# Second pair of broadcast loads issued from ScalarE's queue instead of SyncE's

## The chip, the cores and the metric

The kernel runs on one core of one Trainium2 chip. A core has TensorE (PE), VectorE (DVE), ScalarE (ACT), GpSimd (POOL) and SyncE (SP), each with its own queue of instructions, which it takes in order; they meet only at semaphores. SP computes nothing here, it issues DMAs. The metric is device time in microseconds: the median of three runs before the change is 1626.63 us (1626.59 to 1627.37).

## The reference, cut to what matters

One Mamba-2 style mixer over 4 sequences of 256 tokens and 512 channels, followed by a gated feed-forward layer; a layer norm follows each. The part around the change is the scan inside the mixer:

```
zxbcdt = hidden @ in_proj_w.T                      # gate, x, B, C, dt; x has 128 heads of 64
xBC    = silu(causal conv of 4 taps (xBC) + bias)
A_cum  = cumsum of A * softplus(dt + dt_bias)      # for each head along time
L[i,j] = exp(A_cum[i] - A_cum[j]) for i >= j, else 0
Y      = ((C B^T) * L) @ (x * dt)  + D * x
y      = groupnorm(Y * silu(gate)) * norm_w @ out_proj_w.T
```

The kernel takes the scan in chunks of 64 tokens, but builds for each sequence all the pairs (i, j) with i at or after j, so no state is carried: `L` over 256 tokens is the exp of a difference of running sums.

## The kernel before, in words

The 8192 inner channels are 64 blocks (index `k`) of 128 channels, that is two heads each. 8 blocks make a norm group (index `g`). Blocks run inside a group; at a group's end a burst of 192 matmuls multiplies the group's y by the output weights. Everything is software-pipelined by hand: the order on each engine is the order of the code.

For one block, TensorE does four projection units of 12 matmuls (j = 0, 1 the two token halves of x, j = 2, 3 those of the gate; `project`, seen as L1380), each 128x128 by 512 columns into one of the two banks of the PSUM tensor `ip`. Between units 1 and 2 stands the scan of the block before in 64 small matmuls (`scan`, L1503); between units 2 and 3 or behind them 8 transposes (`turn`, L1483).

ScalarE does for each block, in this order (function `one` under `@block.scalar`):

- the last exps of block k: `decay(k, 2, heads=(1,))` and `decay(k, 3)`, L674. A `decay` reads the broadcast running sums `cum_i`, subtracts the row's own sum by the bias, and writes the exp to PSUM tensor `df`. There are 8 such units `u` a block, two activations each; each increments the semaphore `exp_done`. Unit `u` waits until VectorE has finished unit u-2 (`m_done`), since `df` has two banks.
- `x_tap0(k+1, 0)`, L602: the first tap of the convolution for the token half 0, out of `ip`, into `xc`. It frees nothing by itself: VectorE adds three more taps (L935), and the last of them frees the bank for unit 2 of TensorE.
- `split_hi`, L585: the rounded part of the next input weights; the scaling of the output weights, L703; `x_tap0(k+1, 1)`, L602; two tanh, L607; the rounding of the output weights, L711; two tanh of the gate, L651; and between them the exps of units 0 to 4 of block k+1.

VectorE does the taps (L935), x times D (L1039), the SiLU of x (L996), the masked product of exp and scores `m_sb` (`score`, L1032), the gate (L1002) and x times dt (L1009).

`cum_i` is filled by DMA. Its second index `q` is the pair of sequences: `cum_i[:, 0]` serves units 0 to 3, `cum_i[:, 1]` units 4 to 7. For one pair four DMAs, each of which broadcasts two rows of `cum_scratch` in HBM over 32 partitions, 160 KB each (`load_cum`, L323). The tensor has one buffer for each pair, so block k+1's rows can be loaded only behind block k's exps of the same pair: SP waits for `exp_done` at `k*8 + 4` and then at `k*8 + 8`. In SP's queue a block is: the output weights (L316), four DMAs for pair 0, four for pair 1, the input weights of block k+3 (`load_in`, L291).

Of the kernel before, what the change touches and what calls it, by code (L numbers as in the profile page):

```python
# [35 lines left out]
Q = P // 2  # L36
NCH = L // Q
PAIR = 2
SC = 5 * Q
# [6 lines left out]
STAIR = 32  # L46


def piece(c):

    v = 0 if c in (0, 3) else 1
    n = L - c * Q
    o = 0 if c < 2 else SC - n
    return v, slice(o, o + n)
# [7 lines left out]
def build(nc, hid_t, hid_n, dt_pack, bc_pack, in_pack, out_pack, gu_pack, down_pack, ffn_scale,  # L62
          down_scale, causal, ident_in, out):
    g_scratch = nc.dram_tensor("g_scratch", [NG, P, 2 * PAIR * SC], F32).ap()
    cum_scratch = nc.dram_tensor("cum_scratch", [NH, BATCH, 2, 2 * SC], F32).ap()

    with ExitStack() as ctx:
# [3 lines left out]
        def sem(name):  # L71
            return ctx.enter_context(nc.semaphore(name))
# [39 lines left out]
        with ExitStack() as mixer:  # L112
            def mixer_sb(name, shape):
                return mixer.enter_context(nc.sbuf_tensor(name, shape, F32))
# [3 lines left out]
            cum_i = mixer_sb("cum_i", [P, 2, 2, 2, SC])  # L118
# [46 lines left out]
        cum_in = [sem("cum_in0"), sem("cum_in1")]  # L165
# [13 lines left out]
        exp_done, m_done, scan_go, diag_done = sem("exp_done"), sem("m_done"), sem("scan_go"), sem("diag_done")  # L179
# [31 lines left out]
        def r(ap):  # L211

            return ap.bitcast(F32R)
# [53 lines left out]
        def _(sp):  # L267
# [21 lines left out]
            def load_in(k, par):  # L289
                raw_free(k + 9)  # L290
                sp.dma_start(w_raw[:, par, 0:1029], in_pack[k]).then_inc(raw_in[par], 16)  # L291
# [21 lines left out]
            def load_out(k, par):  # L313
                sp.wait_ge(y_free, k * 2)
                sp.wait_ge(wo_lo_done, k * 2)
                sp.dma_start(wo_raw[:, par, :], out_pack[k]).then_inc(wo_in[par], 16)  # L316

            def load_cum(k, q):
                rows = cum_scratch.rearrange("(k h) s r c -> k s r h c", h=2)[k]
                for b in range(PAIR):  # L320
                    for stair in range(2):
                        p = b * Q + stair * STAIR
                        sp.dma_start(cum_i[p:p + STAIR, q, :, :, :].rearrange("p h v c -> p h (v c)"),  # L323
                                     rows[q * PAIR + b, stair].unsqueeze(0).broadcast_to([STAIR, 2, 2 * SC])).then_inc(cum_in[q], 16)

            sp.wait_ge(stair_done, 1)
            for c in range(NCH):
                v, cols = piece(c)
# [5 lines left out]
            for stair in range(2):  # L334
                for c in range(NCH):
                    v, cols = piece(c)
# [8 lines left out]

            def one(k, par, ahead=2):
                load_out(k + 1, 1 - par)
                for q in range(2):
                    sp.wait_ge(exp_done, k * 8 + 4 * (q + 1))
                    load_cum(k + 1, q)  # L350
                if ahead >= 2:
                    load_in(k + 3, par)

            with group_loop(sp) as g:
                with sp.Fori(0, GB // 2) as pair:
                    for par in range(2):
                        one(g * GB + pair * 2 + par, par)
                for par in range(2):
                    sp.wait_ge(g_stored[par], 16 * NG // 2)
                sp.wait_ge(m_done, (g + 1) * (8 * GB) + 2)  # L360
                sp.dma_start(g_sb[:, :, :], g_scratch[g + 1]).then_inc(g_in, 16)
            with sp.Fori(0, GB // 2 - 2) as pair:
                for par in range(2):
                    one(pair * 2 + (par + (NG - 1) * GB), par)
            one(NBLK - 4, 0)
            one(NBLK - 3, 1, ahead=1)
            one(NBLK - 2, 0, ahead=1)
# [199 lines left out]
        def _(act):  # L567
# [14 lines left out]
            def split_hi(s, par):  # L582
                act.wait_ge(raw_in[par], (s - par) * 8 + 16)
                act.wait_ge(ip_done, (s - 2) * 4 + 2)
                act.copy(r(w_hi[:, par, :]), w_raw[:, par, 0:1024]).then_inc(w_hi_done, 1)  # L585
# [63 lines left out]
            def gate_tanh(k, q, par):  # L649
                act.wait_ge(ip_done, k * 4 + (37 + q))  # L650
                act.activation(g_act[:, par, q * HALF:(q + 1) * HALF], ip[:, q, :], ACT.Tanh,  # L651
                               scale=0.5).then_inc(gtanh_done, 1)

            def x_tap0(k, q, par):
                act.wait_ge(silu_done, k * 2 + 2)
                tap0(k * 4 + (34 + q), None, ip[:, q, :], q, 0, 1 - par)

            def x_tanh(k, q, par):
                tanh(k * 4 + (34 + q), q, x_act[:, par, q * HALF:(q + 1) * HALF])
# [5 lines left out]
            def decay(k, v, heads=(0, 1)):  # L665

                q, half = v // 2, v % 2
                act.wait_ge(cum_in[q], k * 64 + 64)
                for h in heads:
                    u, head = 2 * v + h, bass.ds(k * 2 + h, 1)  # L670
                    act.wait_ge(m_done, k * 8 + (u + 1))
                    for c in ((0, 3), (1, 2))[half]:
                        _, cols = piece(c)
                        last = act.activation(df[:, u % 2, cols], cum_i[:, q, h, half, cols], ACT.Exp,  # L674
                                              bias=neg_cum_j[:, 4 * q + c, head])
                    last.then_inc(exp_done, 1)

            def y_hi(g, c, pos=None):

                t, b0 = chunk_tile(c)  # L680
                pos = c if pos is None else pos
                act.wait_ge(y_mul, g * (2 * GB) + (2 * (b0 + 4) + FIRST - (1 if t < TT // 2 else 0)))
                act.wait_ge(yt_used if pos % 2 == 0 else out_done, g * TT + (pos // 2 + 1))
                act.copy(r(yt_hi[:, pos % 2, :, :]), y_sb[:, b0:b0 + 4, t * P:(t + 1) * P]).then_inc(yhi_done, 1)  # L684

            def one(k, par, kk, g, ahead=2, last=False):
                nxt = 1 - par
                if ahead:
                    decay(k, 2, heads=(1,))
                    decay(k, 3)  # L690
                if ahead == 1:
                    y_hi(g, 0, pos=0)
                if ahead:
                    act.wait_ge(prm_done, k + 11)
                    x_tap0(k + 1, 0, nxt)
                if last and ahead:
                    y_hi(g, 0)
                if ahead == 1:
                    y_hi(g, 2, pos=1)
                if ahead == 2:  # L700
                    split_hi(k + 11, nxt)
                act.wait_ge(wo_in[par], (k - par) * 8 + 16)
                act.activation(wo_raw[:, par, 0:HID], wo_raw[:, par, 0:HID], ACT.Copy,  # L703
                               scale=wo_raw[:, par, HID:HID + 1]).then_inc(wo_scaled, 1)
                if ahead:
                    act.wait_ge(y_mul, k * 2 + 1)
                    x_tap0(k + 1, 1, nxt)
                    x_tanh(k + 1, 0, nxt)
                act.wait_ge(wo_scaled, k + 1)
                act.wait_ge(out_done, g * TT + 1)  # L710
                act.copy(r(wo_hi[:, bass.ds(kk, 1), :]), wo_raw[:, par, 0:HID].unsqueeze(1)).then_inc(wo_hi_done, 1)  # L711
                if ahead:
                    decay(k + 1, 0, heads=(0,))
                    x_tanh(k + 1, 1, nxt)
                    decay(k + 1, 0, heads=(1,))
                    gate_tanh(k + 1, 0, nxt)
                    if not last:
                        decay(k + 1, 1)
                        decay(k + 1, 2, heads=(0,))
                    if ahead == 1:  # L720
                        decay(k + 1, 2, heads=(1,))
                        decay(k + 1, 3)
                    gate_tanh(k + 1, 1, nxt)
                if last and ahead:
                    y_hi(g, 1)
                    square(g, 0)
                elif last:
                    y_hi(g, 1, pos=2)
                    square(g, 0)
                    y_hi(g, 3, pos=3)  # L730

            def square(g, t):
                act.wait_ge(red_done, g * TT + (t + 1))
                act.wait_ge(y_mul, (g + 1) * (2 * GB) + (FIRST - (1 if t < TT // 2 else 0)))
                act.activation(sq[:, :, :], y_sb[:, :, t * P:(t + 1) * P], ACT.Square).then_inc(sq_done, 1)  # L735
# [64 lines left out]
            with group_loop(act) as g:  # L800
                with act.Fori(0, GB // 2 - 1) as pair:
                    for par in range(2):
                        one(g * GB + pair * 2 + par, par, pair * 2 + par, g)
                one(g * GB + (GB - 2), 0, GB - 2, g)
                one(g * GB + (GB - 1), 1, GB - 1, g, last=True)
                burst(g)
# [928 lines left out]
```

## Time and profile before

| | |
|---|---|
| median of the runs | 1626.63 us |
| profiled execution, its own time | 1627.79 us |
| span in its trace | 1626.0 us |
| granted clock of TensorE | 0.999 of full |
| busy: PE, DVE, ACT, POOL | 99%, 81%, 62%, 33% |
| DMAs that fill `cum_i` | 512 of 160 KB, median 3.1 us from issue to landing |

The profile is of one execution. Its page gives the busy share of each engine over the whole span; the timelines give the start and the length of each instruction, with neighbours of one kind merged, and in square brackets how long the engine stood idle before it and what ended that. A matmul of 512 columns is shown with 0.39 to 0.40 us, but they overlap and start every 0.23 us.

### The profile page before, as it was taken

To read this page: it belongs to the slowest core of one execution; us is meant where nothing else is said; L and a number is where in the kernel's file an instruction comes from. 1 tells how busy PE (TensorE), PEld (TensorE's weight loads), DVE (VectorE), ACT (ScalarE), POOL (GpSimd) and SP (SyncE) were. 2 spreads that over 40 slices of the span, in tenths; PEclk is the share of its full clock that TensorE was granted. 3 is DMA by queue.
4 is the path that set the end of the run, shared out by engine and by line. 5 is a ranking of instruction groups with operands and counts; after the bars stand their busy time and mean duration, and the time that the engine had idled before them with its cause. 6 is when DMAs were issued, how large, how long until landed. Compare 5 with 4: busy or idle time off the path is not lost.

```text
span 1626.0 us, 36141 instructions
## 1 busy us (share of the span) xinstructions
PE 1612.7 (99%) x10808; PEld 1284.8 (79%) x10808; DVE 1317.4 (81%) x2034; ACT 1000.6 (62%) x2021; POOL 544.2 (33%) x483
## 2 busy tenths in 40 slices
PE   9999999999999999999999999999999999999998
PEld 6777878787887788778877887788778877777876
DVE  5878887788778877887788778877888788887755
ACT  6557775577557755775577557754775477545421
POOL 3364342244224421442143214422342143325410
PEclk9999999999999999999999999999999999999999
DMA  5247552255325522553155315621552155012101
GB/s 177 83 153 192 147 138 76 72 135 139 84 64 139 142 85 58 137 145 90 51 140 149 85 49 141 155 76 50 149 155 74 48 155 129 27 46 72 65 27 39
DMA packets 75843, 168.13 MB, mean 103 GB/s; under 512 B 15392, under 2 KB 18080, under 8 KB 75680
## 3 DMA queue, kind: packets, MB, share of 16 engines
q1 hardware_dynamic: 75664, 167.05, 37.5%
q10 hardware_dynamic: 144, 0.66, 0.1%
q8 instruction: 17, 0.28, 0.1%
q14 instruction: 18, 0.15, 0.0%
HBM read 157.70 MB, written 9.96 MB: 103 GB/s over the span
## 4 chain that ended last, share of the span: by engine, by line
PE 89%; DVE 4%; POOL 1%; issue 1%; ACT 1%; SPq 1%; DMA 1%; DVEq 0%; ACTq 0%; POOLq 0%
PE ip L1380 44%; PE ip L1566 21%; PE yp L1503 9%; PE ip L1671 3%; PE tr L1483 3%; PE yp L1380 2%; PE df L1608 2%; PE tr L1608 1%; PE yp L1608 1%; PE ip L1608 1%; DVE xc L935 1%; PE yp L1538 1%; DVE red L1102 1%; DVE m_sb L1032 0%; SPq L338 0%
## 5 line engine op out<-in xcount | busy, mean ns | idle before, releaser
L1380 PE MATMUL ip<-x_hi,w_hi 128*128 128x512 f32 x1116 | 453.8, 407 | 2.1 <-DVE xc L935 1.1
L1380 PE MATMUL ip<-x_lo,w_hi 128*128 128x512 f32 x1116 | 442.4, 396 | 0.0
L1380 PE MATMUL ip<-x_hi,w_lo 128*128 128x512 f32 x1116 | 441.8, 396 | 0.0
L674 ACT ACTIVATE df<-cum_i,neg_cum_j 128x256 f32<-128x256 f32 (+3 forms) x1024 | 354.0, 385 | 85.0 <-DVE m_sb L1032 76.0
L935 DVE SCALAR_TENSOR_TENSOR xc<-ip,prm,xc 128x510 f32<-128x510 f32 (+2 forms) x432 | 321.8, 746 | 62.7 <-ACT xc L602 52.1
L1032 DVE SCALAR_TENSOR_TENSOR m_sb<-df,g_sb 128x320 f32<-128x320 f32 x512 | 242.6, 486 | 45.5 <-ACT df L674 35.4
L423 POOL TENSOR_TENSOR w_lo<-w_raw,w_hi 128x1024 fp32r<-128x1024 f32 x71 | 156.1, 2199 | 368.4 <-ACT w_hi L585 368.4
L1380 PEld LDWEIGHTS ip<-x_hi,w_hi 128*128 128x128 f32 x1116 | 210.1, 188 | 59.5 <-issue 12.5
L1380 PEld LDWEIGHTS ip<-x_hi,w_lo 128*128 128x128 f32 x1116 | 210.1, 188 | 50.8
L1380 PEld LDWEIGHTS ip<-x_lo,w_hi 128*128 128x128 f32 x1116 | 210.4, 189 | 45.5
L503 POOL TENSOR_TENSOR work<-work 128x512 f32 (+1 forms) x128 | 162.8, 1294 | 175.5 <-DVE work L1039 175.5
L1566 PE MATMUL ip<-wo_hi,yt_hi 128*128 128x512 f32 x512 | 202.8, 404 | 0.9 <-DVE yt_lo L1047 0.7
L1566 PE MATMUL ip<-wo_hi,yt_lo 128*128 128x512 f32 x512 | 199.0, 396 | 0.0
L1566 PE MATMUL ip<-wo_lo,yt_hi 128*128 128x512 f32 x512 | 198.9, 396 | 0.0
L684 ACT CAST yt_hi<-work 128x512 fp32r<-128x512 f32 x128 | 79.3, 619 | 180.1 <-PE ip L1566 177.4
L602 ACT ACTIVATE xc<-ip,prm 128x512 f32<-128x512 f32 x144 | 112.0, 777 | 79.8 <-PE ip L1380 79.7
L1503 PE MATMUL yp<-m_sb,xs 64*64 64x256 f32 (+3 forms) x4096 | 154.8, 300 | 0.4 <-DVE m_sb L1032 0.4
L1503 PEld LDWEIGHTS yp<-m_sb,xs 64*64 64x64 f32 x4096 | 120.4, 133 | 42.5 <-issue 23.8
L1102 DVE TENSOR_REDUCE red<-sq 128x128 f32<-128x1024 f32 x64 | 127.8, 1998 | 9.3 <-ACT sq L735 9.3
L493 POOL TENSOR_TENSOR inv<-ms,neg_half 128x2 f32<-128x2 f32 (+1 forms) x36 | 35.0, 973 | 293.5 <-DVE ms L1107 293.5
L651 ACT ACTIVATE work<-ip 128x512 f32<-128x512 f32 x128 | 75.2, 587 | 72.6 <-PE ip L1380 72.5
L1566 PEld LDWEIGHTS ip<-wo_hi,yt_lo 128*128 128x128 f32 x512 | 96.5, 188 | 23.5
(237 smaller groups left out, 2249.3 us busy)
## 6 DMA issues: line engine op xcount, KB each, us to landing
cum_i<-cum_scratch SPq DMA_DIRECT2D x512, 160.0 KB, 3.1
w_raw<-in_pack SPq DMA_DIRECT2D x64, 514.5 KB, 4.0
wo_raw<-out_pack SPq DMA_DIRECT2D x64, 257.0 KB, 2.7
w_raw<-gu_pack SPq DMA_DIRECT2D x11, 512.0 KB, 3.6
g_sb<-g_scratch SPq DMA_DIRECT2D x8, 640.0 KB, 5.4
g_scratch<-work SPq DMA_DIRECT2D x7, 640.0 KB, 3.2
w_raw<-bc_pack SPq DMA_DIRECT2D x7, 517.0 KB, 4.1
wo_raw<-down_pack SPq DMA_DIRECT2D x11, 256.0 KB, 2.7
```

The costliest lines, as they stand in the source:

```text
L423: pool.tensor_tensor(r(w_lo[:, par, 0:cols]), w_raw[:, par, 0:cols], w_hi[:, par, 0:cols], ALU.subtract).then_inc(w_lo_done, 1)
L503: pool.tensor_tensor(y_sb[:, bass.ds(kk, 1), o], x_act[:, par, o].unsqueeze(1), g_act[:, par, o].unsqueeze(1), ALU.mult).then_inc(y_mul, 1)
L602: act.activation(xq(buf), bank.rearrange("p (b t) -> p b t", b=PAIR), ACT.Identity, bias=prm[:, par, col + 4:col + 5], scale=prm[:, par, c ...
L674: last = act.activation(df[:, u % 2, cols], cum_i[:, q, h, half, cols], ACT.Exp, bias=neg_cum_j[:, 4 * q + c, head])
L684: act.copy(r(yt_hi[:, pos % 2, :, :]), y_sb[:, b0:b0 + 4, t * P:(t + 1) * P]).then_inc(yhi_done, 1)
L935: dve.scalar_tensor_tensor(o[:, :, s:], i[:, :, :L - s], prm[:, par, col + 3 - s:col + 4 - s], o[:, :, s:], ALU.mult, ALU.add).then_inc(co ...
L1032: dve.scalar_tensor_tensor(m_sb[:, u, :], df[:, u % 2, 0:SC], 1.0, g_sb[:, b, :], ALU.min, ALU.mult).then_inc(m_done, 1)
L1102: dve.tensor_reduce(red[:, t % 2, :], sq[:, :, :].rearrange("p k t -> p t k"), AX.X, ALU.add).then_inc(red_done, 1)
L1380: last = pe.matmul(bank, r(w[:, par, at:at + P]), r(x), start=(n == 0), stop=(n == 3 * KC - 1))
L1503: last = pe.matmul(yp[h * HD:(h + 1) * HD, p, q * L + c * Q:(q + 1) * L], xs[rows, par, 4 * q + c, h * HD:(h + 1) * HD], m_sb[rows, 2 * b ...
L1566: last = pe.matmul(ip[:, t % 2, :], r(y[:, pos % 2, i, :]), r(w[:, b0 + i, :]), start=(c % 2 == 0 and (i, n) == (0, 0)), stop=(c % 2 == 1 ...
L1608: last = pe.matmul(fold_bank(n, to), r(a[:, c * P:(c + 1) * P]), r(b(c)), start=(start and i == 0), stop=(i == 5), skip_group_check=True)
```

## The change

SP's `one` waits only for the first four exp units of a block and issues only pair 0's four DMAs, and goes on to the input weights. ScalarE waits, behind its own last exp of block k, for `exp_done` at `k*8 + 8` and issues the four DMAs of pair 1 for block k+1 from its own queue; the first `x_tap0` of the block stands behind them.

```diff
@@ sync, one(k, par, ahead=2)
                 load_out(k + 1, 1 - par)
-                for q in range(2):
-                    sp.wait_ge(exp_done, k * 8 + 4 * (q + 1))
-                    load_cum(k + 1, q)
+                sp.wait_ge(exp_done, k * 8 + 4)
+                load_cum(k + 1, 0)
                 if ahead >= 2:
                     load_in(k + 3, par)
@@ scalar
+            def load_second_cum(k):
+                rows = cum_scratch.rearrange("(k h) s r c -> k s r h c", h=2)[k]
+                for b in range(PAIR):
+                    for stair in range(2):
+                        p = b * Q + stair * STAIR
+                        act.dma_start(cum_i[p:p + STAIR, 1, :, :, :].rearrange("p h v c -> p h (v c)"),
+                                      rows[PAIR + b, stair].unsqueeze(0).broadcast_to([STAIR, 2, 2 * SC])).then_inc(cum_in[1], 16)
+
             def one(k, par, kk, g, ahead=2, last=False):
                 nxt = 1 - par
                 if ahead:
                     decay(k, 2, heads=(1,))
                     decay(k, 3)
+                    act.wait_ge(exp_done, k * 8 + 8)
+                    load_second_cum(k + 1)
```

On ScalarE, in the first block of the group loop, the exps of units 6 and 7 and what follows them stood before like this (ISA and REGISTER_ALU are the waits and address computations):

```order
L671 REGISTER_ALU
L674 ISA [waits m_done]
L674 ACTIVATE df<-cum_i,neg_cum_j 128x192
L674 ISA
L674 ACTIVATE df<-cum_i,neg_cum_j 128x128
L694 REGISTER_ALU
```

and stand now like this:

```order
L673 ACTIVATE df<-cum_i,neg_cum_j 128x128
L690 ISA [waits exp_done]
L690 DMA cum_i<-cum_scratch 32x2x640
L690 ISA
L690 DMA cum_i<-cum_scratch 32x2x640
L690 ISA
L690 DMA cum_i<-cum_scratch 32x2x640
L690 ISA
L690 DMA cum_i<-cum_scratch 32x2x640
L703 REGISTER_ALU
L654 ISA [waits prm_done]
L598 ISA [waits silu_done]
```

Four DMAs and a wait for ScalarE's own exps have come between the last exp (L674 before, L673 now) and the `x_tap0` behind L598. On SP the same stretch of the group loop is now, from the wait for pair 0's exps on:

```order
L323 ISA [waits exp_done]
L323 DMA cum_i<-cum_scratch 32x2x640
L323 ISA
L323 DMA cum_i<-cum_scratch 32x2x640
L323 ISA
L323 DMA cum_i<-cum_scratch 32x2x640
L323 ISA
L323 DMA cum_i<-cum_scratch 32x2x640
L282 REGISTER_ALU
L291 ISA [waits prm_done,w_lo_done]
L291 DMA w_raw<-in_pack 128x1029
```

The second wait for `exp_done` and four DMAs are gone from between the last L323 and the load of the input weights.

## Rows read from the trace of the kernel before

**Rows 1.** The page, its part 1: busy time of each engine.

```profile
PE 1612.7 (99%) x10808; PEld 1284.8 (79%) x10808; DVE 1317.4 (81%) x2034; ACT 1000.6 (62%) x2021; POOL 544.2 (33%) x483
```

**Rows 2.** Timeline of ScalarE, one block inside a group; start us, us, instruction.

```profile
705.00 2.07 ACT L674 ACTIVATE df<-cum_i,neg_cum_j 128x256 f32<-128x256 f32 x6
707.76 0.78 ACT L602 ACTIVATE xc<-ip,prm 128x512 f32<-128x512 f32 x1 [0.69 <-PE ip L1380]
708.44 1.04 ACT L585 CAST w_hi<-w_raw 128x1024 fp32r<-128x1024 f32 x1
...
710.57 0.78 ACT L602 ACTIVATE xc<-ip,prm 128x512 f32<-128x512 f32 x1 [0.47 <-PE ip L1380]
...
713.72 0.63 ACT L607 ACTIVATE work<-xc 128x512 f32<-128x512 f32 x1 [0.73 <-DVE xc L935]
...
715.91 0.60 ACT L651 ACTIVATE work<-ip 128x512 f32<-128x512 f32 x1 [0.95 <-PE ip L1380]
716.87 0.71 ACT L674 ACTIVATE df<-cum_i,neg_cum_j 128x192 f32<-128x192 f32 x2 [0.37 <-DVE m_sb L1032]
717.87 1.35 ACT L674 ACTIVATE df<-cum_i,neg_cum_j 128x192 f32<-128x192 f32 x4 [0.28 <-DVE m_sb L1032]
...
722.40 0.78 ACT L602 ACTIVATE xc<-ip,prm 128x512 f32<-128x512 f32 x1 [0.68 <-PE ip L1380]
```

**Rows 3.** Timeline of TensorE in the same block: scan, then unit 2.

```profile
710.46 2.41 PE L1503 MATMUL yp<-m_sb,xs 64*64 64x256 f32 x64
712.80 0.50 PE L1380 MATMUL ip<-x_hi,w_hi 128*128 128x512 f32 x1
```

**Rows 4.** Timeline of SP, same block: pair 1's four issues (first, last), input weights.

```profile
707.23 0.32 SPq L323 DMA_DIRECT2D cum_i<-cum_scratch  x1
...
708.73 0.32 SPq L323 DMA_DIRECT2D cum_i<-cum_scratch  x1
...
709.36 0.35 SPq L291 DMA_DIRECT2D w_raw<-in_pack  x1
```

**Rows 5.** Timeline of ScalarE after a late entry into the last group.

```profile
1307.14 0.71 ACT L674 ACTIVATE df<-cum_i,neg_cum_j 128x192 f32<-128x192 f32 x2 [3.15 <-issue]
1307.79 0.76 ACT L602 ACTIVATE xc<-ip,prm 128x512 f32<-128x512 f32 x1
...
1319.07 2.07 ACT L674 ACTIVATE df<-cum_i,neg_cum_j 128x256 f32<-128x256 f32 x6
1321.09 0.76 ACT L602 ACTIVATE xc<-ip,prm 128x512 f32<-128x512 f32 x1
```

**Rows 6.** Timeline of TensorE at the same place.

```profile
1310.95 0.50 PE L1380 MATMUL ip<-x_hi,w_hi 128*128 128x512 f32 x1 [1.09 <-DVE xc L935]
```

**Rows 7.** Timeline of ScalarE at a group's first block, and its next block.

```profile
797.03 0.71 ACT L674 ACTIVATE df<-cum_i,neg_cum_j 128x192 f32<-128x192 f32 x2 [5.20 <-DVE m_sb L1032]
798.40 0.78 ACT L602 ACTIVATE xc<-ip,prm 128x512 f32<-128x512 f32 x1 [0.66 <-PE ip L1380]
...
813.05 0.78 ACT L602 ACTIVATE xc<-ip,prm 128x512 f32<-128x512 f32 x1 [0.69 <-PE ip L1380]
```

**Rows 8.** Timeline of ScalarE at the first block of all, with its one DMA.

```profile
140.40 0.39 ACTq L799 DMA_DIRECT2D g_scratch<-work  x1
141.93 2.08 ACT L674 ACTIVATE df<-cum_i,neg_cum_j 128x256 f32<-128x256 f32 x6 [1.93 <-issue]
143.96 0.76 ACT L602 ACTIVATE xc<-ip,prm 128x512 f32<-128x512 f32 x1
```

**Rows 9.** Timeline of TensorE there: unit 2 of that block.

```profile
147.86 0.50 PE L1380 MATMUL ip<-x_hi,w_hi 128*128 128x512 f32 x1
```

**Rows 10.** What waited for `cum_i`, by tile; and its DMAs, from issue to landing.

```profile
  ACT L674: 2.1, 1
...
DMA to landing us min/median/max: 2.5/3.1/5.3
```

**Rows 11.** Busy time by stretch, SP alone: us, length, granted clock, DMA share, GB/s.

```profile
707.00:711.00 4.00, 1.00 0.97 223
```

## The prediction

> **What bounds the kernel now.** I read the page's busy shares first: TensorE is busy 1612.7 us of a span of 1626.0, every other engine at most 81% [rows 1]. So a change gains only what TensorE idles, 13 us over everything, and costs what it makes TensorE wait. The second view is ScalarE's timeline over one block [rows 2], the engine that gets new work. One block is from one `x_tap0` (L602) to the next: 722.40 - 707.76 = 14.64 us; another is 813.05 - 798.40 = 14.65 [rows 7]. The reader is to see that ScalarE waits six times in it, 0.69 + 0.47 + 0.73 + 0.95 + 0.37 + 0.28 = 3.49 us (0.69 is the wait ahead of the block's first row). Three of these waits are ended by TensorE, three by VectorE: ScalarE is inside a ring. The third view is SP's timeline [rows 4], which shows what the moved work costs an issuer, and the fourth two rare places where the ring ran without TensorE holding it back [rows 5, 6, 8].
>
> **What is removed.** From SP: one wait and four issues a block. SP computes nothing, and nothing shows that anyone waits for it: for `cum_i` one wait of 2.1 us, the first of all [rows 10]. The input weights, issued at 709.36 [rows 4], would go right behind pair 0's loads, about 3 us earlier. They are for a block three further on, so I count that as nothing. When pair 1's DMAs start is nearly the same: SP's first went 0.16 us behind the exps' end (exps end at 705.00 + 2.07 = 707.07 [rows 2], first issue 707.23 [rows 4]), and ScalarE waits for the same count. The last is issued at 708.73 and lands within 5.3 us at most [rows 10], by 714.0; the rows are first needed by the third of the four activations of 717.87 [rows 2], at about 718.5. That is 4.5 us of cover.
>
> **What is added.** ScalarE now does between its last exp and `x_tap0`: the wait for its own exps, 0.16 us; four issues, 707.23 to 708.73 + 0.32 = 709.05, that is 1.82 us with 0.50 from one to the next; then the step from an issue to an activation. For that last step I have bounds only. Below: nothing. Above: SP needed 709.36 - 709.05 = 0.31 us to its next issue [rows 4]. The one DMA that ScalarE issues in this trace is followed by 141.93 - 140.40 - 0.39 = 1.14 us, but a loop is entered there [rows 8]. I take 0.2. The sum is T = 0.16 + 1.82 + 0.2 = 2.18 us from the end of the exps to `x_tap0`. Today the least is -0.05: the exps of 1319.07 end at 1321.14 and `x_tap0` starts at 1321.09 [rows 5].
>
> The bounds of T: the issues could cost only their own 0.32 without the gaps, and the last step nothing: 0.16 + 1.28 = 1.44. Or ScalarE issues as slowly as its one DMA, 0.39 instead of 0.32 [rows 8, 4], and the pitch grows alike, 0.50 x 0.39 / 0.32 = 0.61: 0.16 + 3 x 0.61 + 0.39 + 0.31 = 2.69. I take 2.18, which goes by the nearest rows, four DMAs of just this shape.
>
> Here the Trainium skill is to be weighed. The rows show 0.32 us for an issue, 0.50 from one to the next [rows 4]. "DMA: Bandwidth & Descriptors", section "Issuing engines are not separate DMA queues", says that issuing from several engines only saves the time on the sequencer, which is usually small beside the transfer. Against 3.1 us to landing it is small here too; by that rule alone one would add nothing, and stay at 1626.6. "Perfetto Trace Analysis", section "DMA Instruction — HWDGE (DVE, Sync)", says that the issuing sequencer is held until the reported end, which speaks against a move onto an engine that computes; counted with the reported times alone it gives the low end above, 1.44 in place of 2.18, and the small sum that goes with it. The measured pitch of 0.50 decides for the larger one.
>
> **Is there room for 2.18 us?** Two different questions. (a) Once: how late may `x_tap0` be before TensorE waits? `x_tap0` goes to three taps on VectorE, and the last frees the bank for unit 2. Where that ring limits, unit 2 starts 1310.95 - 1307.79 = 3.16 us behind `x_tap0`, with TensorE idle for 1.09 [rows 5, 6]. In the normal block unit 2 starts 712.80 - 707.76 = 5.04 behind it, right after the scan [rows 3]. So `x_tap0` has 1.88 us of room. (b) Each block again: how long does the ring take when nothing of TensorE holds it? From `x_tap0` over taps, tanh, SiLU of x, `m_sb`, exps, to the next `x_tap0`. Rows 5 show it, 1321.09 - 1307.79 = 13.30 us, with ScalarE late and catching up. That is 1.35 us under TensorE's 14.65. Idle ScalarE time of 3.49 us is no measure: most of it is waiting for VectorE inside the ring, and stays when the ring shifts.
>
> The ring with the change: 13.30 + 0.05 + 2.18 = 15.53 us. It exceeds 14.65 by s = 0.88 us. So VectorE and ScalarE fall behind TensorE by 0.88 us each block, until the 1.88 us of room are used up, and from then on TensorE waits 0.88 us each block ahead of unit 2.
>
> **The sum.** A group: at its first block the exps end at 797.03 + 0.71 = 797.74, `x_tap0` comes at 799.92 instead of 798.40 [rows 7], so 1.52 of the 1.88 are used at once. Seven more blocks add 7 x 0.88 = 6.16. TensorE loses 1.52 + 6.16 - 1.88 = 5.80 us in the group. The burst behind it lets the ring catch up: ScalarE idles 5.20 us at its end [rows 7], so each group begins afresh. Six middle groups: 34.8. First group: exps end at 141.93 + 2.08 = 144.01 [rows 8], `x_tap0` 146.19, unit 2 at 146.19 + 3.16 = 149.35 instead of 147.86 [rows 9]: 1.49, and with no room left 6.16: 7.65. Last group: six further blocks, 5.28, and the pause of 3.15 us on ScalarE [rows 5], of which TensorE felt only 1.09 [rows 6], counts in full: 1.52 + 5.28 - 1.88 + 3.15 - 1.09 = 6.98. Together 34.8 + 7.65 + 6.98 = 49.4 us.
>
> The span becomes 1626.0 + 49.4 = 1675.4. The profiled execution itself took 1627.79, 1.2 above the median of the runs, 1626.63; on the median's scale the forecast is 1626.6 + 49.4 = 1676 us, 3% slower.
>
> With T at its low end, 1.44, s is 0.14 and the middle groups lose nothing (0.78 + 0.98 is under 1.88); first group 0.75 + 0.98 and last 0.78 + 0.84 - 1.88 + 2.06 = 1.8, in all 3.5: 1630. With T at 2.69, s is 1.39: 9.88 for a middle group, 59.3 for six, 2.00 + 9.73 for the first, 2.03 + 8.34 - 1.88 + 2.06 = 10.6 for the last: 81.6, so 1708.
>
> **Rivals.**
>
> 1. Hidden after all. ScalarE waits 3.49 us a block, and 2.18 is less. For it: the plain share, 62% busy [rows 1]. Against it: the 13.30 of rows 5. It holds if T is under 1.30, when the ring fits into 14.65; T's low end of 1.44 just misses that. Time 1626.6, at most a us or two more at first and last group. 8%.
>
> 2. Not slower but faster. The place is SP's queue: the input weights, held back behind pair 1's wait, land about 3 us earlier, and SP's other loads go sooner. It decides if some load is late today. The only wait for `cum_i` is the 2.1 of rows 10, which lies before the loop. If all of that and more like the 1.09 of rows 6 came back: 1626.6 - 3.2 = 1623.4. It needs rival 1's small T as well. 3%.
>
> 3. Issues on ScalarE's queue cost double. For it: the DMA engines are 97% busy in the stretch in which they fall [rows 11], and a second queue then asks for them. Against it: SP issued in just that stretch at 0.32 us each. With a pitch of 1.0 T is 0.16 + 3 x 1.0 + 0.64 + 0.2 = 4.0, s = 2.70, a middle group loses 3.34 + 18.9 - 1.88 = 20.4, six 122, first and last 22.2 and 19.7: 1626.6 + 164 = 1791. 5%.
>
> **How the numbers follow.** 84% to the ring forecast with T between its bounds, 8, 3 and 5% to the rivals. The range: T = 1.8 gives s = 0.50 and 6 x 2.76 + 4.6 + 4.3 = 25.5 us, 1652; T = 2.55 gives s = 1.25 and 6 x 8.76 + 10.6 + 9.6 = 72.8, 1699. Between them I hold four fifths of all, rounded to 1650 and 1700; the ends of T at 1630 and 1708 and the rivals share the rest. A difference of under 0.2% can't be told from none here. Slower 0.89, same 0.07, faster 0.04.
>
> **What would show it.** Right: four DMA rows on ScalarE's queue between L673 and L601, 1.8 us long, and 2.2 us from the exps' end to `x_tap0`; TensorE's waits for VectorE's taps (L935 now) grow from one of 1.1 us to some 55, of 0.9 each; first blocks of a group wait little or not at all; pitch 15.5 instead of 14.65 from the second or third block on; the burst as long as before. Wrong: the pitch stays 14.65 (rival 1), or the issues on ScalarE's queue have another length than SP's (rival 3 if twice as long), or exps wait for DMAs, which no step here expects.

## The result and the profile after

The changed kernel takes 1687.34 us (median of 4 runs, 1686.22 to 1687.90) against 1627.00 us for the kernel before beside it: a ratio of 1.0368, 95% interval 1.0355 to 1.038. That is 60.3 us slower; 1676 was forecast. The profiled span is 1684.4 us, 58.4 longer than before.

The page answers [rows 1] with:

```profile
PE 1618.5 (96%) x10808; PEld 1285.7 (76%) x10808; DVE 1314.5 (78%) x2034; ACT 997.1 (59%) x2021; POOL 542.8 (32%) x483
...
L1389 PE MATMUL ip<-x_hi,w_hi 128*128 128x512 f32 x1116 | 454.3, 407 | 54.6 <-DVE xc L944 53.0
```

On the page before the change the second of these rows was:

```profile
L1380 PE MATMUL ip<-x_hi,w_hi 128*128 128x512 f32 x1116 | 453.8, 407 | 2.1 <-DVE xc L935 1.1
```

Every engine does the same work and is busy for a smaller share. The row is the projection (L1389, L1380 before): TensorE stood idle for 54.6 us ahead of it, 53.0 of them until VectorE's taps had freed the bank. The view of who waited for whom says how often:

```profile
PE ip L1389 <- DVE xc L944: 53.0, 56, 3.1
```

56 waits, the longest 3.1 us; before there was one, of 1.1. And the chain of work that ended last, followed back from the last instruction, has these shares by engine, before and now:

```profile
PE 89%; DVE 4%; POOL 1%; issue 1%; ACT 1%; SPq 1%; DMA 1%; DVEq 0%; ACTq 0%; POOLq 0%
...
PE 56%; DVE 16%; ACT 12%; issue 8%; ACTq 5%; POOL 1%; SPq 1%; DMA 1%; DVEq 0%; POOLq 0%
```

One block on ScalarE, which answers [rows 2] (L601 is the old L602, L673 the old L674):

```profile
719.99 0.78 ACT L601 ACTIVATE xc<-ip,prm 128x512 f32<-128x512 f32 x1 [2.24 <-PE ip L1389]
...
728.52 0.72 ACT L673 ACTIVATE df<-cum_i,neg_cum_j 128x192 f32<-128x192 f32 x2 [1.40 <-DVE m_sb L1041]
729.52 1.35 ACT L673 ACTIVATE df<-cum_i,neg_cum_j 128x192 f32<-128x192 f32 x4 [0.28 <-DVE m_sb L1041]
730.81 0.58 ACT L650 ACTIVATE work<-ip 128x512 f32<-128x512 f32 x1
731.29 2.07 ACT L673 ACTIVATE df<-cum_i,neg_cum_j 128x256 f32<-128x256 f32 x6
733.54 1.78 ACTq L690 DMA_DIRECT2D cum_i<-cum_scratch  x4
735.59 0.78 ACT L601 ACTIVATE xc<-ip,prm 128x512 f32<-128x512 f32 x1 [2.23 <-PE ip L1389]
```

The exps end at 731.29 + 2.07 = 733.36, the first issue comes at 733.54, the fourth ends at 735.32, and `x_tap0` starts at 735.59: T = 0.18 + 1.78 + 0.27 = 2.23 us. The releaser in the brackets, TensorE, is the last one that a semaphore shows; its unit had long been done, and what filled these 2.23 us is ScalarE's own wait and issues. T is the name for this time, from the end of the exps to `x_tap0`. The pitch, from one `x_tap0` to the next block's, is 735.59 - 719.99 = 15.60 us. VectorE's and TensorE's side, the latter answering [rows 3]:

```profile
720.80 4.53 DVE L944 SCALAR_TENSOR_TENSOR xc<-ip,prm,xc 128x510 f32<-128x510 f32 x6 [1.91 <-ACT xc L601]
...
725.25 0.74 DVE L1048 SCALAR_TENSOR_TENSOR work<-work,wo_raw,yp 128x512 f32<-128x512 f32 x1
726.03 1.29 DVE L1005 SCALAR_TENSOR_TENSOR work<-work,xc 128x512 f32<-128x512 f32 x2
727.25 0.74 DVE L1048 SCALAR_TENSOR_TENSOR work<-work,wo_raw,yp 128x512 f32<-128x512 f32 x1
727.90 0.48 DVE L1041 SCALAR_TENSOR_TENSOR m_sb<-df,g_sb 128x320 f32<-128x320 f32 x1
```

```profile
719.79 2.41 PE L1512 MATMUL yp<-m_sb,xs 64*64 64x256 f32 x64
723.17 0.50 PE L1389 MATMUL ip<-x_hi,w_hi 128*128 128x512 f32 x1 [0.96 <-DVE xc L944]
```

VectorE idles 1.91 us until `x_tap0`, then runs six taps, two `y_skip`, the SiLU and the first `m_sb` almost without a gap. TensorE's unit 2 starts 723.17 - 719.99 = 3.18 us behind `x_tap0`, after a wait of 0.96.

The data are not late. On the page the DMAs of ScalarE's queue take longer to land, 4.4 us in the middle against 3.1:

```profile
cum_i<-cum_scratch SPq DMA_DIRECT2D x260, 160.0 KB, 3.1
cum_i<-cum_scratch ACTq DMA_DIRECT2D x252, 160.0 KB, 4.4
```

and in the view of this tile the slowest of all takes 7.6 us, and the exps have waited for a DMA once, for 1.5 us:

```profile
  ACT L673: 1.5, 1
...
DMA to landing us min/median/max: 2.5/3.4/7.6
```

The four issues ahead of the `x_tap0` of 719.99 are over by 719.72 (717.93 + 1.79 in the same timeline); even with 7.6 us the rows are there at 727.3, and the first exp that reads them is the third of the four of 729.52, at about 730.2.

### The profile page after: what moved, and what is told of

Same layout as the page of the kernel before. It is cut to its first block, busy times and chain, and to the rows that moved or that the text cites. A ratio compares the mean times of both kernels' runs of the same rounds, so it can differ in the third digit from the quotient of the medians.

```text
span 1684.4 us, 36099 instructions
## 1 busy us (share of the span) xinstructions
PE 1618.5 (96%) x10808; PEld 1285.7 (76%) x10808; DVE 1314.5 (78%) x2034; ACT 997.1 (59%) x2021; POOL 542.8 (32%) x483
## 4 chain that ended last, share of the span: by engine, by line
PE 56%; DVE 16%; ACT 12%; issue 8%; ACTq 5%; POOL 1%; SPq 1%; DMA 1%; DVEq 0%; POOLq 0%
PE ip L1389 21%; PE ip L1575 20%; DVE xc L944 9%; ACT df L673 4%; ACTq L690 4%; PE ip L1680 3%; DVE m_sb L1041 3%; ACT xc L601 3%; PE yp L1389 2%; ACT w_hi L584 2%; PE df L1617 2%; PE tr L1492 2%; PE tr L1617 1%; PE yp L1617 1%; DVE work L1005 1%
## 5 line engine op out<-in xcount | busy, mean ns | idle before, releaser
L1389 PE MATMUL ip<-x_hi,w_hi 128*128 128x512 f32 x1116 | 454.3, 407 | 54.6 <-DVE xc L944 53.0
L1389 PE MATMUL ip<-x_lo,w_hi 128*128 128x512 f32 x1116 | 443.0, 397 | 0.0
L1389 PE MATMUL ip<-x_hi,w_lo 128*128 128x512 f32 x1116 | 442.5, 397 | 0.0
L673 ACT ACTIVATE df<-cum_i,neg_cum_j 128x256 f32<-128x256 f32 (+3 forms) x1024 | 353.7, 384 | 134.9 <-DVE m_sb L1041 129.2
L944 DVE SCALAR_TENSOR_TENSOR xc<-ip,prm,xc 128x510 f32<-128x510 f32 (+2 forms) x432 | 317.3, 746 | 139.2 <-ACT xc L601 128.9
L1389 PEld LDWEIGHTS ip<-x_hi,w_hi 128*128 128x128 f32 x1116 | 210.5, 189 | 116.1 <-DVE xc L944 66.6
L1389 PEld LDWEIGHTS ip<-x_hi,w_lo 128*128 128x128 f32 x1116 | 210.5, 189 | 51.0
L1389 PEld LDWEIGHTS ip<-x_lo,w_hi 128*128 128x128 f32 x1116 | 210.7, 189 | 45.3
L601 ACT ACTIVATE xc<-ip,prm 128x512 f32<-128x512 f32 x144 | 111.1, 771 | 159.3 <-PE ip L1389 122.0
L1575 PEld LDWEIGHTS ip<-wo_hi,yt_hi 128*128 128x128 f32 x512 | 95.8, 188 | 24.4 <-DVE yt_lo L1056 1.1
```

The lines of the kernel that those rows point to most:

```text
L601: act.activation(xq(buf), bank.rearrange("p (b t) -> p b t", b=PAIR), ACT.Identity, bias=prm[:, par, col + 4:col + 5], scale=prm[:, par, c ...
L944: dve.scalar_tensor_tensor(o[:, :, s:], i[:, :, :L - s], prm[:, par, col + 3 - s:col + 4 - s], o[:, :, s:], ALU.mult, ALU.add).then_inc(co ...
L1389: last = pe.matmul(bank, r(w[:, par, at:at + P]), r(x), start=(n == 0), stop=(n == 3 * KC - 1))
L1575: last = pe.matmul(ip[:, t % 2, :], r(y[:, pos % 2, i, :]), r(w[:, b0 + i, :]), start=(c % 2 == 0 and (i, n) == (0, 0)), stop=(c % 2 == 1 ...
```

## The experiments

The theory: ScalarE and VectorE form a ring from one `x_tap0` to the next, 13.35 us + T long. TensorE needs 14.65. What the ring exceeds that by is paid each block, once 1.86 us of room (5.04 - 3.18, the distance from `x_tap0` to unit 2 without and with a wait) are used up. Rivals: the wait for ScalarE's own exps, the transfers on a second queue, the weights' load that goes earlier, and a price for each issue wherever it stands. All ratios are against the kernel before on the same chip, beside which it took 1627.1 to 1627.6 us.

**e1, the wait alone.**

```diff
                     act.wait_ge(exp_done, k * 8 + 8)
-                    load_second_cum(k + 1)
@@ sync: as before the change
```

> ScalarE keeps the new wait for its own exps, SP issues all eight DMAs as before the change. Ring theory (the loss is what stands between the last exp and x_tap0, T, beyond the 1.3 us that the ring of ScalarE and VectorE has under TensorE's 14.65 us a block): T falls from 2.23 us to about 0.3, the ring is about 13.6 us, TensorE never waits, 1627 to 1629 us. Rival, that waiting for its own exps is what costs (it drains the engine): most of the 60 us stay, above 1650 us.

Measured 1628.00 us, ratio 1.0003 (0.9993 to 1.0012). The wait alone costs nothing that can be told. Its trace holds a second reading of the ring, at the place of [rows 5], where ScalarE again came late and TensorE did not hold it:

```profile
1308.00 0.78 ACT L602 ACTIVATE xc<-ip,prm 128x512 f32<-128x512 f32 x1 [0.28 <-ACT df L674]
...
1321.66 0.78 ACT L602 ACTIVATE xc<-ip,prm 128x512 f32<-128x512 f32 x1 [0.29 <-ACT df L674]
```

The wait is worth T = 0.29 here, and the ring took 1321.66 - 1308.00 = 13.66 us, for 13.35 + 0.29 = 13.64.

**e4, the weights' load alone** (against the kernel before, its loop over q written out).

```diff
                 sp.wait_ge(exp_done, k * 8 + 4)
                 load_cum(k + 1, 0)
+                if ahead >= 2:
+                    load_in(k + 3, par)
                 sp.wait_ge(exp_done, k * 8 + 8)
                 load_cum(k + 1, 1)
-                if ahead >= 2:
-                    load_in(k + 3, par)
```

> All DMAs stay on SP; only the load of the input weights goes ahead of the wait for pair 1's exps, as the change also does. Ring theory: no difference, 1627 us. Rival, that the weights, now in front of pair 1's rows, hold these back (the queue of ScalarE had 4.4 us from issue to landing after the change, SP's 3.1): slower by 5 us or more.

Measured 1627.40 us, ratio 0.9999 (0.9989 to 1.0008): neither gain nor loss.

**e2 and e3, two and three issues on ScalarE, the rest on SP** (n is 2 or 3).

```diff
@@ sync, one
                 sp.wait_ge(exp_done, k * 8 + 4)
                 load_cum(k + 1, 0)
+                sp.wait_ge(exp_done, k * 8 + 8)
+                load_cum(k + 1, 1, first=n)
@@ scalar, load_second_cum, and the counterpart in load_cum
                     for stair in range(2):
+                        if 2 * b + stair >= n:
+                            continue
```

> ScalarE issues two of the four DMAs of pair 1, SP the other two. Ring theory: T = 0.18 + 0.49 + 0.32 + 0.27 = 1.26 us, the ring 13.35 + 1.26 = 14.6 us just fits into 14.65, so almost nothing is lost: 1627 to 1631 us. Rival, a cost for each issue or each byte on the second queue (60 us / 252 issues): half of the loss stays, 1657 us.

> ScalarE issues three of the four. Ring theory: T = 1.75, the ring 15.1 us, s = 0.45 to 0.5 a block; a middle group loses 1.1 + 3.3 - 1.9 = 2.5 to 2.8 us, first and last 4.3 and 4.1: about +25, 1652 us. Rival, proportional cost: 1672 us.

Two issues: 1629.50 us, ratio 1.0010 (1.0000 to 1.0019). Three: 1659.31 us, 1.0194 (1.0177 to 1.0211). Four: 1687.34. So two issues cost 2 us, the third 30, the fourth 28. That is a threshold and no price per issue or byte. It is easy to miss how near two issues are to it. The starts of `x_tap0` at a group's first block, at its last, and at the next group's first, with two issues:

```profile
635.72 0.78 ACT L605 ACTIVATE xc<-ip,prm 128x512 f32<-128x512 f32 x1 [1.33 <-PE ip L1395]
...
738.81 0.78 ACT L605 ACTIVATE xc<-ip,prm 128x512 f32<-128x512 f32 x1 [1.33 <-issue]
...
799.58 0.78 ACT L605 ACTIVATE xc<-ip,prm 128x512 f32<-128x512 f32 x1 [1.33 <-PE ip L1395]
```

and with three:

```profile
647.93 0.78 ACT L605 ACTIVATE xc<-ip,prm 128x512 f32<-128x512 f32 x1 [1.83 <-issue]
...
754.53 0.78 ACT L605 ACTIVATE xc<-ip,prm 128x512 f32<-128x512 f32 x1 [1.82 <-issue]
...
815.24 0.78 ACT L605 ACTIVATE xc<-ip,prm 128x512 f32<-128x512 f32 x1 [1.83 <-issue]
```

With two the pitch is (738.81 - 635.72) / 7 = 14.73 us, already 0.08 over TensorE's, but the first block (1.33 - 0.66, see the table) and the seven further ones (7 x 0.08) use up only 1.2 of the 1.86 us of room, and the burst gives it back: a group takes 799.58 - 635.72 = 163.86 us, and before it took 163.87. With three the pitch is 15.23, and the group takes 167.31. e3 missed its number, 1652, by 7 us: the idle time shown ahead of `x_tap0` is 1.82, not 1.75, and the pitch has 0.06 more than 13.35 + T.

**e5, the issues without the transfers.**

```diff
@@ scalar; sync as before the change
+            def junk(k):
+                act.wait_ge(junk_in, k * 64 + 64)
+                for i in range(4):
+                    act.dma_start(junk_sb[0:STAIR, i, :, :],
+                                  cum_scratch[0:2, 0, 0, 0:8].unsqueeze(0).broadcast_to([STAIR, 2, 8])).then_inc(junk_in, 16)
...
                     act.wait_ge(exp_done, k * 8 + 8)
-                    load_second_cum(k + 1)
+                    junk(k)
```

`junk(k)` needs four such DMAs before it, so this kernel and the next also issue four ahead of the loop over the groups.

> SP loads everything as before the change; ScalarE waits for its exps and issues at the same place four DMAs of 32 x 2 x 8 numbers (2 KB instead of 160) whose data nobody uses. Ring theory: only the issuing counts, so the loss stays, 1680 to 1687 us, if the small ones take as long to issue. Rival, that transfers of the second queue compete with SP's or arrive late: the loss is gone, 1627 to 1635 us.

Measured 1683.19 us, ratio 1.0343 (1.0326 to 1.0361): 55.6 of the 60.3 us are back with 2 KB instead of 160 KB in each DMA and SP's loads as before.

```profile
732.49 2.07 ACT L677 ACTIVATE df<-cum_i,neg_cum_j 128x256 f32<-128x256 f32 x6
734.59 1.76 ACTq L692 DMA_DIRECT2D junk_sb<-cum_scratch  x4
736.63 0.78 ACT L605 ACTIVATE xc<-ip,prm 128x512 f32<-128x512 f32 x1 [2.07 <-issue]
```

Four issues take 1.76 us here and 1.78 with the real rows: the length of an issue does not come from the bytes. T is 2.07 instead of 2.23, since the first issue starts 0.03 us behind the exps and not 0.18. Seven times 0.16 is 1.1 us a group, and the fourth group takes 1.0 less than with the change. Over the whole kernel the two runs differ by 4.1 us, and that has more parts: behind the four additional issues the loop's first `x_tap0` comes 2.3 us later than with the change, and the pause at the entry to the last group, which costs the change 3.6 us (see below), is only 2.83 - 2.07 = 0.8 here:

```profile
1339.01 0.78 ACT L605 ACTIVATE xc<-ip,prm 128x512 f32<-128x512 f32 x1 [2.83 <-issue]
```

**e6, the same small DMAs at another place.** The call `junk(k)` stands behind `gate_tanh(k + 1, 0, nxt)`, without the wait for exps.

> The same four small DMAs, without a wait for exps, behind gate_tanh(k+1, 0), where ScalarE waits 1.40 us for VectorE when the ring runs free. The issues overlap the tanh (0.58) and the gap: 2.05 against 1.97 us, the ring grows by about 0.1 to 13.4 us. Ring theory: nothing lost, 1627 to 1630 us. Rival, that an issue on ScalarE costs wherever it stands: 1680 us.

Measured 1630.13 us, ratio 1.0016 (1.0007 to 1.0026): 2.6 us in place of 55.6 for the same four issues a block, and a hair above the expected 1630.

```profile
717.30 0.60 ACT L654 ACTIVATE work<-ip 128x512 f32<-128x512 f32 x1 [0.95 <-PE ip L1394]
717.31 1.76 ACTq L692 DMA_DIRECT2D junk_sb<-cum_scratch  x4
719.28 2.09 ACT L677 ACTIVATE df<-cum_i,neg_cum_j 128x192 f32<-128x192 f32 x6 [1.38 <-DMA junk_sb<-cum_scratch]
```

The issues start 0.01 us behind the start of the tanh: the queue issues while the datapath still works, and the next activation starts 0.21 us behind the end of the last issue. The exp behind them starts 719.28 - 717.30 = 1.98 us behind the start of the tanh, where it was 0.96 before [rows 2], so only part of the issues lies under the tanh and the old wait of 0.37. The other 1.0 us delays the exps, and the two waits that followed, 0.28 for VectorE and 0.68 for TensorE, are gone from the trace: they took it up. The groups are as long as before (163.89 us for the fourth). So the 2.3 us by which the span is longer are lost elsewhere, 1.6 of them ahead of the loop's first `x_tap0`, behind the four additional issues:

```profile
140.33 2.50 ACTq L812 DMA_DIRECT2D junk_sb<-cum_scratch  x4
```

**e7, the real DMAs behind `x_tap0` instead of ahead of it.**

```diff
                     decay(k, 3)
-                    act.wait_ge(exp_done, k * 8 + 8)
-                    load_second_cum(k + 1)
@@
                     x_tap0(k + 1, 0, nxt)
+                    act.wait_ge(exp_done, k * 8 + 8)
+                    load_second_cum(k + 1)
```

> As the change, but the wait and the four DMAs stand behind x_tap0(k+1, 0) instead of ahead of it. Unit 2 of TensorE is no longer held back by them. Ring theory: the sequencer issues while the activation runs, the next activation comes 1.6 us later than without, the ring is 14.9 to 15.0 us, s = 0.3; a middle group loses 7 x 0.3 - 0.7 = 1.5, first and last some 2 and 4: about +14, 1641 us (with no overlap s = 0.7 and +38, 1665). Rival, that only the delay of x_tap0 and of unit 2 behind it counts: 1627 us.

Measured 1642.96 us, ratio 1.0096 (1.0079 to 1.0113). Moving the wait and the four DMAs past one activation takes away three quarters of the loss, but not all of it, as the rival had it.

```profile
728.75 0.76 ACT L601 ACTIVATE xc<-ip,prm 128x512 f32<-128x512 f32 x1
728.97 1.78 ACTq L690 DMA_DIRECT2D cum_i<-cum_scratch  x4
730.96 1.04 ACT L584 CAST w_hi<-w_raw 128x1024 fp32r<-128x1024 f32 x1 [1.46 <-PE ip L1389]
...
732.54 0.76 ACT L601 ACTIVATE xc<-ip,prm 128x512 f32<-128x512 f32 x1
...
743.60 0.76 ACT L601 ACTIVATE xc<-ip,prm 128x512 f32<-128x512 f32 x1
```

The pitch is 743.60 - 728.75 = 14.85, and a middle group loses 1.4 us, for the 1.5 expected. The second `x_tap0` comes 3.79 us behind the first instead of 2.24, and VectorE, done with its first three taps, idles 1.16 us ahead of the next three, which followed without a gap in the change. The waits of TensorE for these taps that the profile lists are down from 53.0 to 3.9 us; where TensorE loses the rest of the 15 us was not traced.

**e8, a ring that I meant to shorten.** The change as it is, with `scale_out` (L712) and `round_out` (L720) behind `gate_tanh(k + 1, 0, nxt)`.

> The change as it is, with the scaling and the rounding of the output weights (0.63 + 0.51 us) moved from between the x_tap0s and the exps to behind gate_tanh(k+1, 0), into the gap of 1.40 us. Same work on every engine. Ring theory: the ring falls from 15.6 to about 14.5 us, under 14.65; only first and last group lose, 1630 to 1637 us. Rival, that ScalarE simply lacks time or that the DMAs cost: 1680 us or more.

Measured 1687.42 us, ratio 1.0372 (1.0355 to 1.0389). No effect at all, against the expectation of 1630 to 1637; the mean pitch is 15.64, as with the change. Taken alone it spoke for the rival. The trace says what was wrong:

```profile
736.59 0.78 ACT L601 ACTIVATE xc<-ip,prm 128x512 f32<-128x512 f32 x1 [2.23 <-PE ip L1401]
737.27 1.03 ACT L584 CAST w_hi<-w_raw 128x1024 fp32r<-128x1024 f32 x1
738.20 0.78 ACT L601 ACTIVATE xc<-ip,prm 128x512 f32<-128x512 f32 x1
739.75 0.63 ACT L606 ACTIVATE work<-xc 128x512 f32<-128x512 f32 x1 [0.76 <-DVE xc L956]
```

The second `x_tap0` did come earlier, 1.61 us behind the first instead of 2.24. But VectorE was still in its first three taps, and the next tanh waits for these (0.76 us where it was 0.15). Between `x_tap0` and the exps the ring goes over VectorE, and ScalarE's activations there have cover. So the next two runs shortened what VectorE does.

**e9 and e10, the ring shortened on VectorE.** Both keep all four DMAs ahead of `x_tap0`. e9 moves only `y_skip`, e10 also the gate.

```diff
-                y_skip(k, 1, par)
                 if ahead:
                         score(k + 1, 0, 0)
-                        gate(k + 1, 0, nxt)     # e10 only
                         score(k + 1, 0, 1)
+                        gate(k + 1, 0, nxt)     # e10 only
                         score(k + 1, 1, 0)
+                        y_skip(k, 1, par)
```

(in the blocks inside a group; a group's last block and the last blocks of all keep their order)

> e8 left the pitch at 15.6 us because its two activations were not on the ring: VectorE's six taps run without a gap (4.53 us) behind x_tap0, so the ring goes over VectorE there. Here the change as it is, with one VectorE instruction that does lie on the ring, the second y_skip (0.65 us, between the SiLU of x and the first m_sb), moved behind m_sb of unit 2, where VectorE idles 0.48 us for an exp. Ring theory: the ring falls from 15.6 to about 15.0 us, s = 0.3 to 0.35, a middle group loses 1.6 + 7 x 0.33 - 1.9 = 2.0, first and last 3.5 and 6: about +22, 1650 us. Rival, that the loss is on ScalarE's side alone (its time or its queue): no change, 1687 us.

> As e9, and the gate of token half 0 (0.60 us on VectorE) moved behind the m_sb of unit 1, which the exp of unit 3 waits for. Ring theory: the ring is about 14.7 us, near TensorE's 14.65; a middle group loses nothing to 0.3 us, first and last 2 and 4: 1631 to 1638 us, with all four DMAs still on ScalarE ahead of x_tap0. Rival as for e9: 1687 us.

e9: 1653.26 us, ratio 1.0158 (1.0143 to 1.0174). e10: 1641.56 us, 1.0091 (1.0075 to 1.0106). With e10 `x_tap0` stands, at a group's first and last block and the next group's first, at

```profile
639.77 0.78 ACT L601 ACTIVATE xc<-ip,prm 128x512 f32<-128x512 f32 x1 [2.24 <-issue]
...
743.26 0.78 ACT L601 ACTIVATE xc<-ip,prm 128x512 f32<-128x512 f32 x1 [2.37 <-issue]
...
804.40 0.78 ACT L601 ACTIVATE xc<-ip,prm 128x512 f32<-128x512 f32 x1 [2.24 <-issue]
```

T is still 2.24 or more, so nothing was taken off ScalarE's queue; the pitch is (743.26 - 639.77) / 7 = 14.78. Three quarters of the loss vanish by moving two instructions of an engine that the change does not touch. The span of the profiled execution is still 12.6 us above that of the kernel before. Only 0.76 x 6 = 4.6 of them are in the middle groups, 3.5 are the pause at the entry to the last group, and the rest lies in the first and the last; that is why e10 came out above its 1638. e9 is 3 us above its 1650 for the same reason: its middle groups lose 2.1 us each, for the 2.0 expected.

**e11, the same order in the kernel before.**

> The kernel before the change with e10's order on VectorE. TensorE is the bound there, and the ring's room of 1.3 us only grows to about 2.2: 1627 us, at best 1 us faster at the first and last group, where ScalarE comes late. Rival, that VectorE's order also costs time in the kernel before: faster by more than 0.2%.

Measured 1627.01 us, ratio 1.0000 (0.9991 to 1.0009). Where TensorE is the bound, a shorter ring is worth nothing.

**The runs in one table.** T is the idle time ahead of `x_tap0`; pitch the mean of seven blocks in the fourth group; "worked out" is (T - 0.66) + 7 x (pitch - 14.65) - 1.86, not below zero; "measured" is the group's length, from its first `x_tap0` to that of the next group, less the 163.87 us of the kernel before. 0.66 is what `x_tap0` waited for TensorE at a group's first block before [rows 7].

| | T | 13.35 + T | pitch | loss worked out | measured | median, us |
|---|---|---|---|---|---|---|
| two issues (e2) | 1.33 | 14.68 | 14.73 | 0 | 0.0 | 1629.5 |
| three (e3) | 1.82 | 15.17 | 15.23 | 3.4 | 3.4 | 1659.3 |
| four small (e5) | 2.07 | 15.42 | 15.52 | 5.7 | 5.8 | 1683.2 |
| the change | 2.24 | 15.59 | 15.64 | 6.6 | 6.7 | 1687.3 |
| e9, ring less one y_skip | 2.24 | - | 14.99 | 2.1 | 2.1 | 1653.3 |
| e10, less the gate too | 2.24 | - | 14.78 | 0.6 | 0.8 | 1641.6 |

The columns "13.35 + T" and "pitch" hold the ring's length as taken from [rows 5] against the measured one, within 0.1 us. The worked-out loss uses the measured pitch, so it tests the room and the first block, not the ring's length.

## Why the prediction was right, and where it was off

- **TensorE bounds, a gain is impossible, a wait on its bank is what can cost.** Held: e1, e4 and e11 are at 1627 to 1628, and 53.0 of the 58.4 us of the span are one kind of wait.
- **T.** 2.18 forecast, 2.23 measured: 0.18 + 1.78 + 0.27 for 0.16 + 1.82 + 0.20. Right within 0.05. SP's rows were a sound price for ScalarE's issues; ScalarE's one DMA with 0.39 would have been a worse one. The step from the last issue to the activation had only bounds, 0 and 0.31; that the 0.20 picked between them came near 0.27 was a choice, not a reading.
- **The ring of 13.30 us from the one place where ScalarE came late.** Held; e1 showed the same ring again (13.66 us with T = 0.29), and e2 and e3 show the threshold on both sides. The surplus s came out at 0.99 instead of 0.88: 0.05 from T, about 0.04 from three of the seven blocks, whose pitch is 15.68 to 15.70 and not 15.60 (704.31 to 719.99, for one), and 0.02 left over. In two of the three the same six exps take 2.14 or 2.15 us instead of 2.07:

```profile
715.61 2.14 ACT L673 ACTIVATE df<-cum_i,neg_cum_j 128x256 f32<-128x256 f32 x6
```

The kernel before has that too, at the same two blocks of a group, but there the wait for TensorE covered it:

```profile
690.35 2.15 ACT L674 ACTIVATE df<-cum_i,neg_cum_j 128x256 f32<-128x256 f32 x6
```

- **The room of 1.88 us.** 1.86.
- **A middle group.** 5.80 forecast, 6.74 measured. This is the term that was too small: 7 x 0.11 = 0.8 of the missing 0.94 is the surplus, 0.08 the later first block and the smaller room, and 0.1 is not accounted for. Six groups make 5.6 us.
- **The first group.** 7.65 forecast; at the second group's first block `x_tap0` is 316.19 - 306.73 = 9.46 us later than before, of which 1.6 is the delay of that block itself: 7.9.
- **The last group.** 6.98 forecast; what is left of 58.4 is 58.4 - 7.9 - 6 x 6.74 = 10.1. The pause that stood at 1307.14 before [rows 5] is there again, 0.4 us longer and at another place, between the issues and `x_tap0`:

```profile
1337.60 1.78 ACTq L690 DMA_DIRECT2D cum_i<-cum_scratch  x4
1343.24 0.78 ACT L601 ACTIVATE xc<-ip,prm 128x512 f32<-128x512 f32 x1 [5.82 <-issue]
```

5.82 less the usual 2.24 is 3.6. That the whole of the pause would count in a ring without slack was right; its size and the last blocks came to 3.1 more than forecast. What causes the pause was not settled. It comes once, where the code of the last group is entered, in the kernel before and in e1 (3.44 us) too, and its size differs from kernel to kernel (0.8 in e5).

- **Rival 1, hidden.** It would have been true with half the issues. Its argument, 3.49 us of idle time on ScalarE against 2.2 of new work, fails for the reason given: e8 took 1.1 us out of ScalarE's way to the exps and gained nothing.
- **Rival 2, SP's queue as a gain.** e4 alone: 0.9999.
- **Rival 3, dearer issues beside SP's.** An issue took 0.32 us in the median, SP's length, and 0.62 at the longest:

```profile
L690 ACTq DMA_DIRECT2D cum_i<-cum_scratch x252: 322/323/619, 143.2 to 1436.5; - x126
```

- **The two rules of the Trainium skill.** The four issues held ScalarE up for 1.78 us and more, while the bytes made no difference (e5). By the rule that issuing from several engines only saves the sequencer's time ("DMA: Bandwidth & Descriptors", section "Issuing engines are not separate DMA queues") nothing was to be had from the transfers, and e4 and e5 agree. But taken alone it gave 1626.6 us in the prediction, and 1687 was measured: the time of the issues, small beside the 4.4 us to landing, was on ScalarE's way to `x_tap0`. By the rule that the issuing sequencer is held until the reported end ("Perfetto Trace Analysis", section "DMA Instruction — HWDGE (DVE, Sync)") the issues stand in ScalarE's order like work, and e5 agrees with that.

The forecast of the time was 11 us too low (49.4 against 60.3 us). Of these 9.0 are in the span: 5.6 in the middle groups, 3.1 in the last, 0.2 in the first. The other 1.9 are how far the two profiled executions lie from their medians: 1687.34 - 1686.22 after, 1627.79 - 1627.00 before.

## What to carry to other kernels

An engine's idle share is a poor guide to what it can take on when its waits lie inside a ring with a second engine (here 3.49 us of waits a block, and a threshold at T = 1.3). Look for a place in the trace where that ring ran late and nothing of the bounding engine held it (here 13.30 us against 14.65): the difference is what may be added each period; how late one period may start before the bounding engine waits (here 1.86 us) is what may be added once. When DMAs must be issued by a computing engine, put them where it waits for others (e6: 2.6 us against 55.6 for the same four), or keep only as many on it as the ring has room for (e2). Here it is best to leave all on SP, which computes nothing.

## What the runs showed of the hardware that was not expected

- ScalarE's queue issues DMAs while an activation runs: the first of four started 0.01 us behind a tanh of 0.60 us, and 0.22 behind `x_tap0` (728.75, 728.97). In the change, where a wait for ScalarE's own exps stands ahead of the issues, the first one came 0.18 us behind the exps' end (733.36, 733.54).
- An issue does not depend on the bytes: four of 2 KB took 1.76 us, four of 160 KB 1.78.
- From the end of the last issue to the next activation's start it was 0.27 us (735.32 to 735.59) in the change, and 0.21 in e6 (719.07 to 719.28) and e7 (730.75 to 730.96).
